# Preparing one batch ahead of an attention stage and the other three inside its turns, with operands read in place

## The chip, the cores and the metric

The kernel runs on one core of a Trainium2 chip. The metric is device time in microseconds (us) from launch to the last output; the time of before is the median of three runs.

## The reference, cut to what matters

The input is `x` of 4 batches, 1024 tokens and 128 channels in float32. Two layers follow each other.

```python
xn = _layernorm(x)
x = x + L0_attn(xn) + L0_ffn(xn)      # causal attention, 16 heads of 64, keys and values by a latent of 128
                                      # FFN with blocks of 16 quantised to FP4: gate, up, silu, down
xn = _layernorm(x)
x = x + L1_attn(xn) + L1_ffn(xn)      # 16 heads of 8 with a relative bias; FFN 128 -> 512 -> 128, ternary weights, gelu

def fp4_quant_dequant(x):             # blocks of 16 along the last dimension
    scale = max(max(abs(xb)) / 6.0, 1e-12)
    return GRID[searchsorted(MID, abs(xb / scale))] * sign(xb) * scale
```

## The kernel before

The work is three blocks in a row, and each block begins when every engine has ended the one before it. The opening (block A) loads tokens and weights, normalises and quantises all four batches, and leaves for each batch the transposed normalised tokens (`xnT`), the latent (`latT`) and the transposed quantised tokens (`xqT`); it also turns and quantises the weights and makes the rows of the second layer's bias. The first attention (block B) has 32 turns, one for each batch and pair of heads, and each turn also carries one token tile of the FP4 FFN; a turn makes the keys and queries of the next one, and GpSimd copies the next turn's operands into fixed tiles, since TensorE, ScalarE and GpSimd run the turns in a hardware loop. VectorE's turns are written out. A ring of three PSUM slots of two banks, counted by semaphores, orders what TensorE writes and ScalarE and VectorE read. The second layer (block D) begins with normalisation, transposes (`T`), queries (`Q`), keys (`K`) and values (`V`), woven with its FFN, then the second attention.

Of the kernel before, what the change touches and what calls it, by code (L numbers as in the profile page):

```python
# [27 lines left out]
def two_layers(nc, x, w_kv_down, w_kv_up, w_q, w_out, w_gate, w_up, w_down,  # L28
# [11 lines left out]
    with ExitStack() as ctx:  # L40
# [48 lines left out]
        std_ready = sem("std_ready")  # L89


        L0 = ExitStack()
        with L0:
# [9 lines left out]
            causal = s0("causal", [P, 2, P], BF16)  # L103


            A = ExitStack()
            with A:
                sa = lambda name, shape, dt=F32: sb(name, shape, dt, A)
                xn_tok = sa("xn_tok", [P, TILES, C])
# [4 lines left out]
                stat = sa("stat", [P, 6, TILES])  # L114
                blk = sa("blk", [P, 4, T // FP4_BLOCK])
                wkd = sa("wkd", [C, P])
# [32 lines left out]
                ln_step = sem("ln_step")  # L149
                sq_done = sem("sq_done")  # L150
                std_done = sem("std_done")
# [32 lines left out]
                def sqbuf(b):  # L184

                    return [xq_tok, tmp_u, tmp_e, tmp_s][b][:, :].rearrange("p (t c) -> p t c", c=C)

                assert B == 4
                LN_FIRST = 3 * B + 2 * B

# [11 lines left out]
                def _(sp):  # L202
                    for b in range(B):
                        sp.dma_start(x_tok[:, b * TPB:(b + 1) * TPB, :], x_v[:, b * TPB:(b + 1) * TPB, :]).then_inc(x_in[b], 16)
                    sp.dma_start(wkd[:, :], w_kv_down).then_inc(w_in, 16)
# [6 lines left out]
                    sp.dma_start(W2_raw[:, :], W2).then_inc(w1_in, 16)  # L212
                    sp.wait_ge(w_in, 64)
# [64 lines left out]
                @blockA.vector  # L278
                def _(dve):
                    q = [0]  # L280

                    def quantise(b):
                        dve.wait_ge(ln_step, LN_FIRST + 2 * (b + 1))
                        if b:

                            dve.wait_ge(grp_full, group_at["xq", b - 1, 1] + 1)
                        if b == 1:

                            dve.wait_ge(off_act, 6)
                            nc.vector.tensor_tensor(rest[:, :, :], offs[:, :, 0, :], x_part[:, :, 0, :], ALU.subtract).then_inc(rest_step, 1)  # L290
                            nc.vector.tensor_copy(dcol[:, 1:2], offs[:, 0, 0, 0:1]).then_inc(d_step, 1)
                            dve.wait_ge(d_step, 1)
                            nc.vector.tensor_copy(dcol_r[:, 0:1], dcol[:, 1:2]).then_inc(d_step, 1)
                            dve.wait_ge(d_step, 2)
                            nc.vector.tensor_copy(dcol[:, 2:3], dcol_r[:, 0:1].bitcast(F32)).then_inc(d_step, 1)
                            dve.wait_ge(d_step, 3)
                            nc.vector.tensor_tensor(dcol[:, 3:4], dcol[:, 1:2], dcol[:, 2:3], ALU.subtract).then_inc(d_step, 1)
                            dve.wait_ge(flip_step, 2)
                            dve.wait_ge(d_step, 4)
                            for r in range(2):  # L300
                                nc.vector.tensor_scalar(steps_sb[:, r, T:2 * T], ones[0:HEADS, 0:1].broadcast_to([HEADS, T]), dcol[:, 2 + r:3 + r], None, ALU.mult)                                    .then_inc(steps_set, 1)
                        if b == 2:
                            dve.wait_ge(off_act, 7)
                            nc.vector.tensor_tensor(rest[:, :, :], rest[:, :, :], x_part[:, :, 1, :], ALU.subtract).then_inc(rest_step, 1)
                            dve.wait_ge(grp_free, group_at["abs", 0, 0] + 1)
                            nc.vector.tensor_scalar(tscale[:, :], asum[:, :], 1.0 / (F * C), 1e-8, ALU.mult, ALU.max).then_inc(t_scaled, 1)
                            dve.wait_ge(t_scaled, 1)
                            nc.vector.reciprocal(tinv[:, :], tscale[:, :]).then_inc(t_scaled, 1)
                        q[0] = fp4(dve, xn_tok[:, b * TPB:(b + 1) * TPB, :].rearrange("p t c -> p (t c)"), xq_tok[:, :], T // FP4_BLOCK, q[0])
                    layer_norm_vector(nc, dve, x_tok, xn_tok, sqbuf, stat, (B, TPB, C), ln_step, sq_done, std_done, x_in, quantise)  # L310
                    q = q[0]

                    dve.wait_ge(gu_in, 96)
                    q = fp4(dve, wgu_raw[:, :, :].rearrange("p k c -> p (k c)"), wgu_raw[:, :, :].rearrange("p k c -> p (k c)"), 6 * C // FP4_BLOCK, q)
                    q = fp4(dve, wd_raw[:, :], wd_raw[:, :], I // FP4_BLOCK, q)

                @blockA.scalar
                def _(act):
# [9 lines left out]
                    layer_norm_scalar(nc, act, xn_tok, sqbuf, stat, eps_col, (B, TPB, C), ln_step, sq_done, std_done)  # L328
                    act.wait_ge(w1_in, 96)
                    for i, (junk, w) in enumerate(((ta, W1_raw), (tb, W2_raw))):  # L330
                        nc.scalar.activation(junk[:, :], w[:, :], ACT.Abs, accum_out=absum[:, i:i + 1]).then_inc(abs_done, 1)
                    for g, (kind, b, h) in enumerate(groups):
                        bank = banks[g % 8]
                        at = b * T + h * BANK
                        if (kind, b, h) in (("xn", 1, 0), ("xn", 2, 0)):
                            act.wait_ge(rest_step, b)
                            nc.scalar.activation(x_part[:, :, b, :], rest[:, :, :], ACT.Copy).then_inc(off_act, 1)
# [25 lines left out]
                        elif kind in ("gate", "up"):  # L363
                            o = 0 if kind == "gate" else I
                            nc.scalar.activation(wguT[:, o:o + I], bank[:, 0:I], ACT.Copy).then_inc(grp_free, 1)
                        else:
                            dst = {"xn": xnT, "lat": latT, "xq": xqT}[kind]
                            nc.scalar.activation(dst[:, at:at + BANK], bank, ACT.Copy).then_inc(grp_free, 1)

                @blockA.tensor  # L370
                def _(pe):
                    pe.wait_ge(pool_ready, 3)
                    for g, (kind, b, h) in enumerate(groups):
# [6 lines left out]
                        elif kind == "w4":  # L380
                            pe.wait_ge(w_in, 64)
# [10 lines left out]
                        elif kind == "xn":  # L392

                            pe.wait_ge(ln_step, LN_FIRST + 2 * (b + 1))
                            for j in range(4):
                                last = nc.tensor.transpose(bank[:, j * P:(j + 1) * P], xn_tok[:, b * TPB + 4 * h + j, :], ident[:, :])
                        elif kind == "lat":

                            pe.wait_ge(grp_free, g - 1)
# [6 lines left out]
                        elif kind in ("gate", "up"):  # L406
                            pe.wait_ge(q_step, FP4_OPS * (B + 1))
                            for j, (o, n) in enumerate(IC):
                                last = nc.tensor.transpose(bank[:, o:o + n], wgu_raw[0:n, (0 if kind == "gate" else 3) + j, :], ident[0:n, 0:n])
                        else:  # L410
                            pe.wait_ge(q_step, FP4_OPS * (B + 2))
# [6 lines left out]
            with Bx:  # L418
                sB = lambda name, shape, dt=F32: sb(name, shape, dt, Bx)
                PT_BUFS = 4  # L420
                wq_s, wk_s, wv_s, wo_s = (sB(n, [P, P]) for n in ("wq_s", "wk_s", "wv_s", "wo_s"))
                lat_s = sB("lat_s", [P, T])
                xn_s = sB("xn_s", [P, T])
                xq_s = sB("xq_s", [P, P])
# [20 lines left out]
                above = sB("above", [P, F])  # L445
                below = sB("below", [P, F])
                six = sB("six", [P, 6])
                t_step = sem("ternary_step")
# [5 lines left out]
                staged_in = sem("staged_in")  # L454
                staged_out = sem("staged_out")
# [30 lines left out]

                def freed(eng, it, n):

                    eng.wait_ge(free[n % RING], FREE0 + it * PER + n // RING + 1)

                def filled(eng, it, n):

                    eng.wait_ge(full[n % RING], FULL0 + it * PER + n // RING + 1)
# [67 lines left out]

                blockB = Bx.enter_context(nc.Block())

                @blockB.gpsimd
                def _(pool):

                    def stage_in(b, g, it):
                        nc.gpsimd.tensor_copy(wk_s[:, :], wkv_all[:, ds(g * P, P)])
                        nc.gpsimd.tensor_copy(wq_s[:, :], wq_all[:, ds(g * P, P)])
                        nc.gpsimd.tensor_copy(lat_s[:, :], latT[:, ds(b * T, T)])  # L570
# [4 lines left out]
                    def stage_out(g):  # L575
                        nc.gpsimd.tensor_copy(wo_s[:, :], wo_all[:, ds(g, 1), :].rearrange("p a c -> p (a c)")).then_inc(staged_out, 1)
# [1243 lines left out]
```

## Time and profile before

| what | before |
| --- | --- |
| median of 3 runs | 2330.8 us (2328.78 to 2331.32) |
| the profiled execution's own time | 2329.29 us |
| its span | 2327.4 us |
| TensorE busy | 2166.9 us, 93% of the span |
| VectorE busy | 1676.7 us, 72% |
| ScalarE busy | 1368.0 us, 59% |
| GpSimd busy | 152.1 us, 7% |
| TensorE busy, 0 to 100 us of the span | 42.62 us |
| TensorE busy, 480 to 960 us (first attention) | 459.29 us |
| TensorE busy, 1380 to 1400 us (between the blocks) | 12.35 us |

Busy time is a mean over stages with different limits; a change in one stage is read from that stage, from the wait that ends last there. In the rows of a timeline below, each line gives the start in us, the duration in us (of all its merged instructions), the engine, the source line, the operation, what it writes and reads, and the number of instructions; a bracket gives idle time just before it on its engine and what ended that. PE is TensorE, PEld its weight load, DVE VectorE, ACT ScalarE, POOL GpSimd, SP the queue of transfers.

### The profile page before, as it was taken

How to read it: one execution, taken by the hardware profiler on the slowest of the kernel's cores; microseconds unless marked ns; L12 is line 12 of the kernel's file. 1: busy time of each engine (PE TensorE's matmuls, PEld its weight loads, DVE VectorE, ACT ScalarE, POOL GpSimd, SP SyncE). 2: the span in 40 equal slices, each digit the busy share in tenths (PEclk: the TensorE clock that was granted, in tenths of full speed). 3: DMA queues.
4: the chain of work that ended last, by engine and by line, in shares of the span. 5: the costliest groups of instructions: out<-in, count | busy, mean ns of one | idle time of the engine just before them, and what ended most of it. 6: DMA issues, size and time to landing. Idle time of an engine off the chain costs nothing. (4 is left out here: it accounts for less than half of the span.)

```text
span 2327.4 us, 47308 instructions
## 1 busy us (share of the span) xinstructions
PE 2166.9 (93%) x19395; PEld 1342.4 (58%) x19395; DVE 1676.7 (72%) x2110; ACT 1368.0 (59%) x2161; POOL 152.1 (7%) x285
## 2 busy tenths in 40 slices
PE   3599999999999999999999989999999999999998
PEld 2467666666667666666667656544444444444444
DVE  8677777777777777777777764777777777777770
ACT  4456555565656555565656544266666666666666
POOL 2301001010101001010101000200000000000000
PEclk8799999999999999999999999999999999999999
DMA  3100000000000000000000019311111111110000
GB/s 106 14 0 0 0 0 0 0 0 0 0 0 0 0 0 0 0 0 0 0 0 0 0 17 225 68 20 20 20 20 29 20 28 35 23 20 20 11 2 10
DMA packets 41105, 41.24 MB, mean 18 GB/s; under 512 B 21345, under 2 KB 33601, under 8 KB 40866
## 3 DMA queue, kind: packets, MB, share of 16 engines
q1 hardware_dynamic: 39842, 39.05, 8.0%
q8 instruction: 78, 1.28, 0.2%
q10 hardware_dynamic: 1152, 0.64, 0.1%
q14 instruction: 33, 0.27, 0.0%
HBM read 27.71 MB, written 11.70 MB: 17 GB/s over the span
## 5 line engine op out<-in xcount | busy, mean ns | idle before, releaser
L1576 DVE TENSOR_REDUCE nm_half<-slot 128x2 f32<-128x1024 f32 x512 | 606.4, 1221 | 163.1 <-PE slot L1357 118.0
L1559 ACT ACTIVATE pT<-slot 128x1024 f32<-128x1024 f32 x512 | 505.7, 1026 | 269.2 <-PE slot L1466 214.7
L848 ACT ACTIVATE prob<-slot,negmax 128x1024 f32<-128x1024 f32 (+6 forms) x448 | 316.8, 718 | 214.4 <-DVE negmax L906 139.0
L682 PE MATMUL slot<-k_hl,q_hl 64*128 64x512 f32 (+3 forms) x2560 | 355.7, 358 | 57.7 <-ACT prob L848 55.3
L682 PEld LDWEIGHTS slot<-k_hl,q_hl 64*128 64x128 f32 x2560 | 252.6, 185 | 101.7 <-ACT prob L848 74.9
L717 PEld LDWEIGHTS slot<-ident,prob 128*128 128x128 f32 x2304 | 254.1, 141 | 87.9 <-issue 61.9
L717 PE MATMUL slot<-ident,prob 128*128 128x128 f32 x2304 | 288.3, 275 | 0.0
L729 PE MATMUL yspace<-probT,v_sb 128*64 128x512 f32 (+3 forms) x1536 | 275.9, 494 | 0.0
L559 DVE COPY probT<-slot 128x768 f32<-128x768 f32 (+1 forms) x192 | 166.8, 869 | 150.4 <-PE slot L717 147.6
L1432 PE MATMUL yspace<-pT,v 128*32 128x512 f32 x2048 | 267.0, 603 | 1.6 <-ACT y_raw L1546 0.8
L829 ACT ACTIVATE probT<-slot 128x1024 f32<-128x1024 f32 x192 | 170.0, 886 | 143.7 <-PE slot L717 122.1
L1460 PE MATMUL slot<-qs,ks 49*128 49x512 f32 x1024 | 240.3, 471 | 15.1 <-DVE nm_half L1576 7.5
L1352 PE MATMUL slot<-ks,qs 48*128 48x512 f32 x1024 | 241.5, 471 | 11.0 <-DVE nm_half L1576 8.0
L906 DVE TENSOR_REDUCE negmax<-slot 128x1 f32<-128x1024 f32 (+2 forms) x192 | 191.9, 1041 | 78.3 <-PE slot L705 78.3
L1352 PEld LDWEIGHTS slot<-ks,qs 48*128 48x128 f32 x1024 | 95.9, 184 | 152.5 <-DVE nm_half L1576 85.6
L1460 PEld LDWEIGHTS slot<-qs,ks 49*128 49x128 f32 x1024 | 95.6, 184 | 133.8 <-DVE nm_half L1576 59.3
L729 PEld LDWEIGHTS yspace<-probT,v_sb 128*64 128x64 f32 x1536 | 96.7, 136 | 112.8 <-issue 92.0
L1466 PE MATMUL slot<-band,flipb 64*128 64x176 bf16 (+4 forms) x3456 | 161.4, 226 | 0.0
L1466 PEld LDWEIGHTS slot<-band,flipb 64*128 64x128 bf16 x3456 | 106.3, 95 | 49.3 <-issue 35.4
L682 PE MATMUL yspace<-k_hl,q_hl 64*128 64x512 f32 (+2 forms) x512 | 109.8, 353 | 0.0
L903 DVE TENSOR_REDUCE negmax<-slot 128x2 f32<-128x1024 f32 (+3 forms) x128 | 96.9, 798 | 0.0
L848 ACT ACTIVATION_READ_ACCUMULATOR prob<-slot,negmax 128x1 f32 x448 | 90.3, 202 | 0.0
(234 smaller groups left out, 2512.5 us busy)
## 6 DMA issues: line engine op xcount, KB each, us to landing
qs<-q_hi SPq DMA_DIRECT2D x64, 64.0 KB
qs<-q_lo SPq DMA_DIRECT2D x64, 64.0 KB
ks<-k_hi SPq DMA_DIRECT2D x64, 64.0 KB
ks<-k_lo SPq DMA_DIRECT2D x64, 64.0 KB
x_tok<-in_L_attn_x_dram SPq DMA_DIRECT2D x4, 512.0 KB, 7.8
q_hi<-qk_out SPq DMA_DIRECT2D x4, 512.0 KB, 4.3
q_lo<-qk_out SPq DMA_DIRECT2D x4, 512.0 KB, 6.0
k_hi<-qk_out SPq DMA_DIRECT2D x4, 512.0 KB, 6.5
```

The costliest lines, as they stand in the source:

```text
L682: nc.tensor.matmul(own_ps[a][:, o:o + m], q_hl[hq][own, i * P:(i + 1) * P], k_hl[hk][own, o:o + m], start=(k == 0), stop=(k == 3 and o + m ...
L717: last = nc.tensor.transpose(ps[:, a * BANK + j * P:a * BANK + (j + 1) * P], prob[a][:, p_at(4 * c + j, kt)], ident[:, :])
L729: last = nc.tensor.matmul(ybank[c][a * HS:(a + 1) * HS, j0:BANK], v_sb[:, kt, a * HS:(a + 1) * HS], probT[m % PT_BUFS][:, a, j0:BANK], sta ...
L829: copy_probT(act, it, m, lambda out, src: nc.scalar.activation(out, src, ACT.Copy))
L848: last = nc.scalar.activation(prob[a][:, p_at(i, 0, w)], ps[:, o:o + w], ACT.Exp, bias=negmax[:, i, a:a + 1], accum_out=sums[:, i, a:a + 1])
L906: nc.vector.tensor_reduce(negmax[:, i, a:a + 1], ps[:, 0:w], AX.X, ALU.max, negate=True).then_inc(neg_ready, 1)
L1352: last_ = nc.tensor.matmul(ps[:, a * BANK:(a + 1) * BANK], qs[s][own, p, i * P:(i + 1) * P], ks[s][own, p, h * BANK:(h + 1) * BANK], start ...
L1432: last_ = nc.tensor.matmul(ymain[32 * j:32 * j + 32, :], v4[g % 2][:, kt, j, :], pT[j // 2][m % PT_DEEP][:, j % 2, :], start=(kt == 0), st ...
L1460: last_ = nc.tensor.matmul(ps[:, a * BANK:(a + 1) * BANK], ks[s][own, hp, kt * P:(kt + 1) * P], qs[s][own, hp, c * BANK:(c + 1) * BANK], s ...
L1466: last_ = nc.tensor.matmul(ps[:, a * BANK + o:a * BANK + o + w], flipb[own, f, :], band[own, f, 2 * g + hp, part, x:x + w], start=False, s ...
L1559: nc.scalar.activation(pT[hp][m % PT_DEEP][:, :, :], slot[at["x", n] % RING][:, :].rearrange("p (j t) -> p j t", t=BANK), ACT.Exp)\
L1576: nc.vector.tensor_reduce(nm_half[:, h, :, p * TPB + i], slot[pos % RING][:, :].rearrange("p (a t) -> p a t", t=BANK), AX.X, ALU.max, nega ...
```

## The change

The opening now loads batch 0 first, normalises it from `bn_stats` moments, and quantises and transposes that batch alone; the moments of the other 24 token tiles are taken at the opening's end. The other three batches follow as six halves of 512 tokens: VectorE normalises and quantises a half in four portions within the two turns ahead of turn 4j+2, and in that turn TensorE turns it (eight transposes), ScalarE copies it out, and TensorE multiplies its latent. The hardware loops of TensorE and ScalarE become 32 written-out turns, and TensorE reads its operands at constant addresses where they lie, so GpSimd's copies go. In the last turn the places of the next keys and queries are taken by the normalisation and the transposes of the second layer's first batch. The transfers of some of the second layer's constants move into the opening.

```diff
-                groups = [("bias", 0, 0), ("bias", 1, 0), ("w4", 0, 0), ("w1", 0, 0), ("w2", 0, 0)]
-                for b in range(B):
-                    groups += [("xn", b, 0), ("xn", b, 1), ("lat", b, 0), ("lat", b, 1), ("xq", b, 0), ("xq", b, 1)]
-                    if b == 0:
-                        groups += [("abs", 0, 0)]
-                groups += [("gate", 0, 0), ("up", 0, 0), ("down", 0, 0)]
+                groups = [("bias", 0, 0), ("bias", 1, 0), ("xn", 0, 0), ("xn", 0, 1), ("lat", 0, 0), ("lat", 0, 1), ("w4", 0, 0), ("w1", 0, 0), ("w2", 0, 0),
+                          ("xq", 0, 0), ("xq", 0, 1), ("abs", 0, 0), ("gate", 0, 0), ("up", 0, 0), ("down", 0, 0)]
...
                 @blockA.sync
                 def _(sp):
-                    for b in range(B):
+                    def tokens(b):
                         sp.dma_start(x_tok[:, b * TPB:(b + 1) * TPB, :], x_v[:, b * TPB:(b + 1) * TPB, :]).then_inc(x_in[b], 16)
+                    tokens(0)
                     sp.dma_start(wkd[:, :], w_kv_down).then_inc(w_in, 16)
...
                     sp.dma_start(W2_raw[:, :], W2).then_inc(w1_in, 16)
+                    for b in range(1, B):
+                        tokens(b)
...
                 @blockA.vector
                 def _(dve):
...
-                    layer_norm_vector(nc, dve, x_tok, xn_tok, sqbuf, stat, (B, TPB, C), ln_step, sq_done, std_done, x_in, quantise)
...
+                    def first_moments(b):
+                        own = range(b * TPB, (b + 1) * TPB)
+                        dve.wait_ge(x_in[b], 16)
+                        for t in own:
+                            op = nc.vector.bn_stats(sixes0[:, t, :], x_tok[:, t, :])
+                        op.then_inc(m0_step, 1)
+                        dve.wait_ge(m0_step, 2 * b + 1)
+                        for t in own:
+                            op = nc.vector.bn_aggr(moments0[:, t, :], sixes0[:, t, :])
+                        op.then_inc(m0_step, 1)
+                    first_moments(0)
+                    dve.wait_ge(std0_done, 1)
+                    nc.vector.reciprocal(rstd0[:, 0:TPB], std0[:, 0:TPB]).then_inc(r0_set, 1)
+                    dve.wait_ge(r0_set, 1)
+                    for t in range(TPB):
+                        op = nc.vector.tensor_scalar(xn_tok[:, t, :], x_tok[:, t, :], moments0[:, t, 0:1], rstd0[:, t:t + 1], ALU.subtract, ALU.mult)
+                    op.then_inc(xn0_set, 1)
+                    dve.wait_ge(xn0_set, 1)
+                    q = fp4(dve, xn_tok[:, :, :].rearrange("p t c -> p (t c)"), xq_tok[:, :], T // FP4_BLOCK, 0)
...
                     dve.wait_ge(gu_in, 96)
                     q = fp4(dve, wgu_raw[:, :, :].rearrange("p k c -> p (k c)"), wgu_raw[:, :, :].rearrange("p k c -> p (k c)"), 6 * C // FP4_BLOCK, q)
...
                     q = fp4(dve, wd_raw[:, :], wd_raw[:, :], I // FP4_BLOCK, q)
+                    for b in range(1, B):
+                        first_moments(b)
+                    dve.wait_ge(std0_done, 2)
+                    nc.vector.reciprocal(rstd0[:, TPB:TILES], std0[:, TPB:TILES]).then_inc(r0_set, 1)
+                    dve.wait_ge(r0_set, 2)
...
                 def _(act):
...
-                    layer_norm_scalar(nc, act, xn_tok, sqbuf, stat, eps_col, (B, TPB, C), ln_step, sq_done, std_done)
...
+                    act.wait_ge(m0_step, 2)
+                    nc.scalar.activation(std0[:, 0:TPB], moments0[:, 0:TPB, 1], ACT.Sqrt, bias=eps_col[:, 0:1]).then_inc(std0_done, 1)
...
+                    act.wait_ge(m0_step, 2 * B)
+                    nc.scalar.activation(std0[:, TPB:TILES], moments0[:, TPB:TILES, 1], ACT.Sqrt, bias=eps_col[:, 0:1]).then_inc(std0_done, 1)
+                    act.wait_ge(cb_in, 64)
+                    nc.scalar.activation(bqk[:, 0:1], bqk[:, 0:1], ACT.Copy, scale=HD1 ** -0.5).then_inc(bq_scaled, 1)
...
+                PREP_TURNS = [4 * j + 2 for j in range(PREPS)]
+                PREP_AT = TQ
...
+                def lap(it, n):
+                    return it * PER + sum(x < it for x in PREP_TURNS) + n // RING + (1 if it in PREP_TURNS and n >= PREP_AT else 0)
...
                 def turns(eng, body):
-                    with eng.Fori(0, B) as b:
-                        with eng.Fori(0, PAIRS) as g:
-                            body(b, g, b * PAIRS + g)
+                    for it in range(TURNS):
+                        body(it // PAIRS, it % PAIRS, it)
...
+                def prep_ops(dve, j):
+                    nb = BANK // FP4_BLOCK
+                    v = lambda a: a.rearrange("p (k j) -> p k j", j=FP4_BLOCK)
+                    wide = lambda a: a.unsqueeze(2).broadcast_to([P, nb, FP4_BLOCK])
+                    u, e = above, below
+                    def normal():
+                        if j:
+                            prep_filled(dve, j - 1, 0)
+                            prep_filled(dve, j - 1, 1)
+                        else:
+                            dve.wait_ge(t_step, 10)
+                        for k in range(4):
+                            t = TPB + 4 * j + k
+                            op = nc.vector.tensor_scalar(xn_half[:, k, :], x_tok[:, t, :], moments0[:, t, 0:1], rstd0[:, t:t + 1], ALU.subtract, ALU.mult)
+                        op.then_inc(prep_step, 1)
...
+                    amax, scale, rs, inv = (qblk[:, r, :] for r in range(4))
+                    fp4_steps(dve, v(xn_half[:, :, :].rearrange("p t c -> p (t c)")), v(u), v(u), e, u, u, v(u),
+                              amax, scale, rs, inv, wide, prep_step, lambda k: j * PREP_OPS + 1 + k, ops)
...
-                    stage_in(0, 0, 0)
-                    stage_out(0)
...
-                    with pool.Fori(0, PAIRS - 1) as g:
-                        next_turn(0, g + 1, g + 1)
-                    with pool.Fori(0, B - 1) as b:
...
                     def next_keys(it):
-                        pe.wait_ge(staged_in, it + 2)
+                        b, g = (it + 1) // PAIRS, (it + 1) % PAIRS
...
                         ps = claim(it, TK)
+                        if it == TURNS - 1:
...
+                            pe.nop().then_inc(full[TK % RING], 1)
+                            pe.nop().then_inc(free[TK % RING], 1)
+                            return
                         for h in range(2):
-                            last = nc.tensor.matmul(ps[:, h * BANK:(h + 1) * BANK], wk_s[:, :], lat_s[:, h * BANK:(h + 1) * BANK], start=True, stop=True)
+                            last = nc.tensor.matmul(ps[:, h * BANK:(h + 1) * BANK], wkv_all[:, g * P:(g + 1) * P], latT[:, b * T + h * BANK:b * T + (h + 1) * BANK],
+                                                    start=True, stop=True)
                         last.then_inc(full[TK % RING], 1)
...
                     def next_queries(it):
+                        b, g = (it + 1) // PAIRS, (it + 1) % PAIRS
+                        if it == TURNS - 1:
+                            pe.wait_ge(xn_set, 1)
                         ps = claim(it, TQ)
+                        if it == TURNS - 1:
+                            for t in range(TPB):
+                                last = nc.tensor.transpose(ps[:, t * P:(t + 1) * P], xn_early[:, t * C:(t + 1) * C], ident[:, :])
+                            last.then_inc(full[TQ % RING], 1)
+                            return
                         for h in range(2):
-                            last = nc.tensor.matmul(ps[:, h * BANK:(h + 1) * BANK], wq_s[:, :], xn_s[:, h * BANK:(h + 1) * BANK], start=True, stop=True)
+                            last = nc.tensor.matmul(ps[:, h * BANK:(h + 1) * BANK], wq_all[:, g * P:(g + 1) * P], xnT[:, b * T + h * BANK:b * T + (h + 1) * BANK],
+                                                    start=True, stop=True)
                         last.then_inc(full[TQ % RING], 1)
...
+                        def prep_turned(j, r):
+                            pe.wait_ge(prep_step, j * PREP_OPS + (1 if r == 0 else PREP_OPS))
+                            pe.wait_ge(free[r], FREE0 + prep_lap(j))
+                            for k in range(4):
+                                src = xn_half[:, k, :] if r == 0 else above[:, k * C:(k + 1) * C]
+                                last = nc.tensor.transpose(slot[r][:, k * P:(k + 1) * P], src, ident[:, :])
+                            last.then_inc(full[r], 1)
+                        def prep_latent(j):
+                            prep_freed(pe, j, 0)
+                            pe.wait_ge(free[2], FREE0 + prep_lap(j))
+                            o = T + j * BANK
+                            nc.tensor.matmul(slot[2][:, 0:BANK], wkd[:, :], xnT[:, o:o + BANK], start=True, stop=True).then_inc(full[2], 1)
...
                         turned(11)
                         hidden()
+                        if it in PREP_TURNS:
+                            prep_turned(PREP_TURNS.index(it), 0)
+                            prep_turned(PREP_TURNS.index(it), 1)
                         for m in (9, 10, 11):
                             product(m)
+                        if it in PREP_TURNS:
+                            prep_latent(PREP_TURNS.index(it))
                         next_queries(it)
                         down()
...
-                        next_high(it, TK, k_hl)
+                        if it < TURNS - 1:
+                            next_high(it, TK, k_hl)
+                        else:
+                            known = (B - 1) * TPB
+                            act.wait_ge(moment_step, 2 * known)
+                            nc.scalar.activation(std2[:, 0:known], moments[:, 0:known, 1], ACT.Sqrt, bias=eps_col[:, 0:1]).then_inc(std_ready, 1)
...
                         hidden()
-                        next_high(it, TQ, q_hl)
+                        if it in PREP_TURNS:
+                            j = PREP_TURNS.index(it)
+                            for r, dst in enumerate((xnT, xqT, latT)):
+                                prep_filled(act, j, r)
+                                o = T + j * BANK
+                                nc.scalar.activation(dst[:, o:o + BANK], slot[r][:, 0:BANK], ACT.Copy).then_inc(free[r], 1)
+                        if it < TURNS - 1:
+                            next_high(it, TQ, q_hl)
+                        else:
+                            filled(act, it, TQ)
+                            frees(nc.scalar.activation(xnT[:, 0:T], slot[TQ % RING][:, :], ACT.Copy), TQ)
                     turns(act, body)
-                    known = (B - 1) * TPB
-                    act.wait_ge(moment_step, 2 * known)
-                    nc.scalar.activation(std2[:, 0:known], moments[:, 0:known, 1], ACT.Sqrt, bias=eps_col[:, 0:1]).then_inc(std_ready, 1)
...
+                    def prep(it, place):
+                        for j, turn in enumerate(PREP_TURNS):
+                            ops = prep_ops(dve, j)
+                            if it in (turn - 2, turn - 1):
+                                first, last = ((0, 1), (1, 5), (5, 8), (8, PREP_OPS))[2 * (it - turn + 2) + place]
+                                for k in range(first, last):
+                                    ops[k]()
...
                         ffn(0, 2)
+                        if it == TURNS - 1:
+                            freed(dve, it - 1, TO)
...
                         ffn(8, 9)
-                        next_low(it, 0, TK, k_hl)
+                        if it < TURNS - 1:
+                            next_low(it, 0, TK, k_hl)
+                        else:
+                            dve.wait_ge(t_step, 10)
+                            dve.wait_ge(std_ready, 1)
+                            known = slice(0, (B - 1) * TPB)
+                            nc.vector.reciprocal(rstd2[:, known], std2[:, known]).then_inc(rstd_set, 1)
+                            dve.wait_ge(rstd_set, 1)
+                            for t in range(TPB):
+                                op = nc.vector.tensor_scalar(xn_early[:, t * C:(t + 1) * C], x_tok[:, t, :], moments[:, t, 0:1], rstd2[:, t:t + 1], ALU.subtract, ALU.mult)
+                            op.then_inc(xn_set, 1)
...
                             moments_of(finished)
+                        prep(it, 0)
                         filled(dve, it, TDN)
                         xt = x_tok[:, ds(it, 1), :].rearrange("p a c -> p (a c)")
...
-                        next_low(it, 1, TQ, q_hl)
+                        if it < TURNS - 1:
+                            next_low(it, 1, TQ, q_hl)
...
                         nc.vector.tensor_tensor(xt, slot[TO % RING][:, :].rearrange("p (t c) -> p t c", c=C), xt, ALU.add)\
                             .then_inc(free[TO % RING], 1)
+                        prep(it, 1)
...
-                CT = [("T", 0), ("Q", 0), ("K", 0), ("T", 1), ("V", 0), ("Q", 1), ("K", 1), ("T", 2), ("V", 1), ("Q", 2), ("K", 2), ("T", 3), ("V", 2),
+                CT = [("Q", 0), ("K", 0), ("T", 1), ("V", 0), ("Q", 1), ("K", 1), ("T", 2), ("V", 1), ("Q", 2), ("K", 2), ("T", 3), ("V", 2),
...
-                    with nc.allow_non_contiguous_dma(reason="a bias to one value a partition, once"):
-                        sp.dma_start(bqk[:, 0:1], bq1.unsqueeze(1)).then_inc(cb_in, 16)
-                        sp.dma_start(bqk[:, 1:2], bk1.unsqueeze(1)).then_inc(cb_in, 16)
-                        sp.dma_start(b1_col[:, :], b1.rearrange("(k p) -> p k", p=P)).then_inc(cb_in, 16)
-                    sp.dma_start(bv_row[:, :], bv1.unsqueeze(0).broadcast_to([P, C])).then_inc(cb_in, 16)
-                    sp.dma_start(bsum[:, 0, :], bo1.unsqueeze(0).broadcast_to([P, C])).then_inc(cb_in, 16)
-                    sp.dma_start(bsum[:, 1, :], b2.unsqueeze(0).broadcast_to([P, C])).then_inc(cb_in, 16)
+                    sp.dma_start(bsum[:, 0, :], bo1.unsqueeze(0).broadcast_to([P, C])).then_inc(bsum_in, 16)
+                    sp.dma_start(bsum[:, 1, :], b2.unsqueeze(0).broadcast_to([P, C])).then_inc(bsum_in, 16)
...
-                    act.wait_ge(cb_in, 96)
-                    nc.scalar.activation(bqk[:, 0:1], bqk[:, 0:1], ACT.Copy, scale=HD1 ** -0.5).then_inc(bq_scaled, 1)
...
-                            if (kind, b) == ("Q", 0):
-                                act.wait_ge(bq_scaled, 1)
...
-                    inverse(1, slice(0, (B - 1) * TPB))
-                    normal(0)
...
-                    dve.wait_ge(bq_scaled, 1)
```

The rest of the diff adapts tile declarations and semaphore counts, replaces the other staged operands in the same way, and deletes the old layer-norm helpers.

## Rows read from the trace of the kernel before

**Rows 1.** Timeline of the opening, core 0: batch 0, gate weights, first attention matmul.

```profile
23.90 1.22 DVE L1762 TENSOR_REDUCE blk<-xn_tok 128x64 f32<-128x1024 f32 x1
...
70.95 0.95 DVE L1762 TENSOR_REDUCE blk<-wgu_raw 128x48 f32<-128x768 f32 x1
...
87.20 3.64 PE L628 MATMUL slot<-lat_s,wk_s 128*128 128x512 f32 x4 [3.88 <-POOL xq_s L573]
```

**Rows 2.** Timeline of a turn's end and the next one's start, batch 3.

```profile
1299.11 1.98 PE L634 MATMUL slot<-xn_s,wq_s 128*128 128x512 f32 x4
...
1305.73 3.35 DVE L906 TENSOR_REDUCE negmax<-slot 128x1 f32<-128x1024 f32 x3 [0.92 <-PE slot L705]
...
1308.25 1.19 PE L682 MATMUL slot<-k_hl,q_hl 64*128 64x512 f32 x8 [0.74 <-ACT prob L848]
```

**Rows 3.** Timeline of the second layer's start: first queries, a batch's transposes.

```profile
1393.74 5.73 PE L1311 MATMUL slot<-xnT,w4T 128*128 128x512 f32 x8 [3.45 <-ACT xnT L1502]
...
1409.89 1.04 PE L1303 MATMUL slot<-ident,xn_tok 128*128 128x128 f32 x8
```

More of the change, by code:

```diff
@@ L89, in two_layers @@
         std_ready = sem("std_ready")
+        b1_col = sb("b1_col", [P, FC])
+        bqk = sb("bqk", [P, 2])
+        bv_row = sb("bv_row", [P, C])
+        rstd2 = sb("rstd2", [P, TILES])
+        cb_in = sem("cb_in")
+        bq_scaled = sem("bq_scaled")
+        rstd_set = sem("rstd_set")
+        xn_set = sem("xn_set")
         L0 = ExitStack()
@@ L212, in _ @@
                     sp.dma_start(W2_raw[:, :], W2).then_inc(w1_in, 16)
+                    for b in range(1, B):
+                        tokens(b)
+                    with nc.allow_non_contiguous_dma(reason="a bias to one value a partition, once"):
+                        sp.dma_start(bqk[:, 0:1], bq1.unsqueeze(1)).then_inc(cb_in, 16)
+                        sp.dma_start(bqk[:, 1:2], bk1.unsqueeze(1)).then_inc(cb_in, 16)
+                        sp.dma_start(b1_col[:, :], b1.rearrange("(k p) -> p k", p=P)).then_inc(cb_in, 16)
+                    sp.dma_start(bv_row[:, :], bv1.unsqueeze(0).broadcast_to([P, C])).then_inc(cb_in, 16)
                     sp.wait_ge(w_in, 64)
@@ L334, in _ @@
                         at = b * T + h * BANK
-                        if (kind, b, h) in (("xn", 1, 0), ("xn", 2, 0)):
-                            act.wait_ge(rest_step, b)
-                            nc.scalar.activation(x_part[:, :, b, :], rest[:, :, :], ACT.Copy).then_inc(off_act, 1)
+                        if kind in ("gate", "down"):
+                            part = 1 if kind == "gate" else 2
+                            act.wait_ge(rest_step, part)
+                            nc.scalar.activation(x_part[:, :, part, :], rest[:, :, :], ACT.Copy).then_inc(off_act, 1)
+                        if kind == "w4":
+                            act.wait_ge(w1_in, 96)
+                            for i, (junk, w) in enumerate(((ta, W1_raw), (tb, W2_raw))):
+                                nc.scalar.activation(junk[:, :], w[:, :], ACT.Abs, accum_out=absum[:, i:i + 1]).then_inc(abs_done, 1)
                         act.wait_ge(grp_full, g + 1)
@@ L646, in values @@
                             for k in range(TPB):
-                                last = nc.tensor.matmul(ps[:, k * P:(k + 1) * P], lat_s[:, k * P:(k + 1) * P], wv_s[:, :], start=True, stop=True)
+                                last = nc.tensor.matmul(ps[:, k * P:(k + 1) * P], latT[:, b * T + k * P:b * T + (k + 1) * P], wkv_all[:, HD + g * P:HD + (g + 1) * P],
+                                                        start=True, stop=True)
                             last.then_inc(full[TV % RING], 1)
@@ L763, in project @@
                                 for t in range(4 * c, 4 * c + 4):
-                                    last = nc.tensor.matmul(ps[:, t * P:(t + 1) * P], y_sb[:, t * P:(t + 1) * P], wo_s[:, :], start=True, stop=True)
+                                    last = nc.tensor.matmul(ps[:, t * P:(t + 1) * P], y_sb[:, t * P:(t + 1) * P], wo_all[:, g, :], start=True, stop=True)
                             last.then_inc(full[TO % RING], 1)
@@ L1322, in up @@
                     def up(t, f):
-                        if f == 0 and t % 2 == 0:
+                        if f == 0 and t % 2 == 0 and t:
                             ring_freed(pe, 0, c_at["T", t // 2])
@@ L1648, in _ @@
                     normal(3)
-                    for kind, b in CT[3:]:
+                    for kind, b in CT[2:]:
                         if kind == "V":
```

200 lines of the change are left out of this document (67 added, 133 removed).

## The prediction

> VectorE's chain bounds the opening; the attention turns are bound by TensorE, with short waits on ScalarE.
>
> Opening [rows 1]: quantising starts at 23.90 us with batch 0 and reaches the gate weights at 70.95; attention's first matmul starts at 87.20. With one batch normalised from moments, I put the first quantising at about 11.5 and the gate weights at about 23.5, since one quantiser pass is near 8.7 us and the small bias steps take 3. The rest up to 84 stays, 24 moment tiles and a root add some 9 us, the end of the saved step rows perhaps 2, and 3 us of staging copies go. The first attention matmul should come near 48: about 39 us saved.
>
> Given back [rows 2, 3]: each of six half batches puts eight transposes (1.04 us) and half a two-bank product (1.98 / 2) on TensorE, 2.0 us each, 12 us in all. VectorE has 0.92 us idle ahead of a turn's first maxima, and the new operations there take about 1.4 us in one turn and 2.1 in the next. The excess, some 1.7 us a half, lands in TensorE's wait on the first exponentials, which already stands at 0.74: about 10 us.
>
> Stage boundary [rows 3]: the first query product of the second layer waits until 1393.74 for transposed operands and then runs at a low clock. With the operands made in the last turn it could start near 1386; since the row loads that follow hang on a serial queue of transfers, I count 6 of those 8 us, and 1 for the dropped keys. Operands read in place were copied off the path, so the turns themselves gain nothing.
>
> Sum: -39 + 22 - 7 = -24 us.
>
> The strongest way to a slower kernel is that the 32 unrolled turns on TensorE and ScalarE issue worse than the loop did, by 1.2 us a turn, which with -24 ends near 2345 us; VectorE's turns are unrolled already and show no such wait.
>
> I predict 2307 us, 2296 to 2320; chances 0.91 faster, 0.03 within 0.2%, 0.06 slower.

## The result, and the profile after

Four executions of each kernel were timed.

| what | before | after |
| --- | --- | --- |
| median | 2330.14 us (2328.78 to 2331.32) | 2304.98 us (2304.65 to 2307.86) |
| ratio of the times | | 0.9897, 95% [0.9884, 0.991] |
| profiled execution's own time, and its span | 2329.29 us, 2327.4 us | 2304.86 us, 2303.1 us |
| first matmul of attention | 87.20 us | 51.88 us |
| residual add that ends turn 0 | 135.31 us | 99.92 us |
| residual add that ends the last turn | 1384.16 us | 1370.90 us |
| first score product of the second layer | 1442.4 us | 1419.6 us |

The kernel is 1.03% faster, and 2304.98 us lies inside the predicted range. The two spans differ by 24.3 us, which falls into four stretches: the opening is 35.4 us shorter (135.31 - 99.92), the 31 turn intervals from the end of turn 0 to the end of the last turn are 22.1 us longer (1248.85 us before, 1270.98 after), the way from there to the second layer's first score product is 9.5 us shorter (58.2 and 48.7), and the second layer ends 1.5 us sooner, at its last projection. That projection ran for 3.43 us before, with a granted clock of 0.57, and for 2.05 us after, with a granted clock of 1.00:

```profile
2319.04 3.43 PE L1391 MATMUL slot<-w4T,y_T 128*128 128x128 f32 x16 [1.11 <-ACT y_T L1550]
```

```profile
2296.02 2.05 PE L1497 MATMUL slot<-w4T,y_T 128*128 128x128 f32 x16 [1.11 <-ACT y_T L1652]
```

The change is not what brings this. The kernel before with nothing but its turns written out (experiment 1) also took 2.05 us there, and two variants of the kernel after (experiments 3 and 6) took 3.62 and 3.54.

Busy time of the engines, from the page of the kernel after:

```profile
PE 2154.1 (94%) x19387; PEld 1347.6 (59%) x19387; DVE 1670.4 (73%) x2208; ACT 1319.2 (57%) x2121; POOL 47.5 (2%) x61
```

GpSimd lost its copies, 152.1 us to 47.5, and ScalarE 48.8 us; neither set the pace of a turn, and the turns did not become shorter for it.

The opening, from the timeline of the kernel after. These lines answer to [rows 1]:

```profile
9.64 4.55 DVE L304 TENSOR_SCALAR xn_tok<-x_tok,moments,rstd 128x128 f32<-128x128 f32 x8
14.23 1.22 DVE L1813 TENSOR_REDUCE blk<-xn_tok 128x64 f32<-128x1024 f32 x1
...
25.89 0.93 DVE L1813 TENSOR_REDUCE blk<-wgu_raw 128x48 f32<-128x768 f32 x1
...
38.54 8.90 SPq L236 DMA_DIRECT2D step_rows<-steps_sb  x16
...
45.22 0.30 DVE L338 RECIPROCAL rstd<-std 128x24 f32<-128x24 f32 x1 [0.38 <-ACT std L397]
50.80 2.00 POOL L645 TENSOR_SCALAR xn_early<-W1T,tinv 128x512 f32<-128x512 f32 x1 [35.46 <-SPq L450]
...
51.88 3.37 PE L679 MATMUL slot<-latT,wkv_all 128*128 128x512 f32 x4 [12.65 <-ACTq L887]
```

Quantising starts at 14.23 instead of 23.90 and reaches the gate weights at 25.89 instead of 70.95. VectorE's last operation ends at 45.52. The block still doesn't end there: GpSimd, which has been idle for 35 us, is released by SyncE's queue at 50.80. SyncE issues the 16 stores of the saved step rows from 38.54 to 47.44 us and then waits for them to land, as the profile's waits of SyncE in the first 55 us say (line, what it waited for, us in total, times, longest):

```profile
SPq L239 <- DMA step_rows<-steps_sb: 2.8, 1, 2.8
```

A prepared turn, an ordinary one, and the new work on TensorE, from the timeline after. These answer to [rows 2]:

```profile
141.69 0.68 DVE L1820 TENSOR_TENSOR xn_early<-xn_early 128x512 f32<-128x512 f32 x1
142.40 0.69 DVE L1821 TENSOR_TENSOR xn_early<-xn_early 128x512 f32<-128x512 f32 x1
143.13 0.69 DVE L1822 TENSOR_TENSOR xn_early<-xn_early,qblk 128x512 f32<-128x512 f32 x1
143.74 3.35 DVE L1009 TENSOR_REDUCE negmax<-slot 128x1 f32<-128x1024 f32 x3
146.25 1.20 PE L745 MATMUL slot<-k_hl,q_hl 64*128 64x512 f32 x8 [1.58 <-ACT prob L930]
...
391.07 3.35 DVE L1009 TENSOR_REDUCE negmax<-slot 128x1 f32<-128x1024 f32 x3 [1.11 <-PE slot L768]
393.59 1.19 PE L745 MATMUL slot<-k_hl,q_hl 64*128 64x512 f32 x8 [0.72 <-ACT prob L930]
...
505.97 0.60 PE L803 MATMUL slot<-ident,xn_half 128*128 128x128 f32 x4
506.41 0.63 PE L803 MATMUL slot<-ident,xn_early 128*128 128x128 f32 x4
...
508.42 1.13 PE L810 MATMUL slot<-xnT,wkd 128*128 128x512 f32 x2
```

The last line is the half's one product, its latent, which the trace shows as two matmuls. A half has two portions of VectorE's work that stand behind a turn's residual add, ahead of the next maxima: one in the turn ahead of the prepared one, one in the prepared turn itself. With the second of them the maxima start 3.20 us after the residual add at 140.54 instead of 2.33 us (391.07 - 388.74), and TensorE waits 1.58 us for the first exponentials instead of 0.72. Windows from one residual add to the next (bounds, length, busy time and instructions of PE, PEld, DVE, ACT and POOL, granted clock, DMA share, GB/s) of the kernel after:

```profile
140.54:183.64 43.10, 40.39 (x319) 29.24 (x319) 30.86 (x44) 24.25 (x49) 0.00 (x0) 1.00 0.00 1
388.74:429.21 40.47, 38.61 (x309) 27.86 (x309) 30.36 (x46) 22.68 (x46) 0.00 (x0) 1.00 0.01 1
...
469.80:513.80 44.00, 41.78 (x320) 30.62 (x319) 31.28 (x46) 24.24 (x49) 0.00 (x0) 0.96 0.00 1
```

A prepared turn is 2.63 us longer than an ordinary one: TensorE is busy 1.78 us longer (40.39 and 38.61), and 0.86 is the longer wait. The third window is the prepared turn in which the granted clock fell for a while to its lower level, which cost 0.8 us more. The turn ahead of a prepared one, which holds the first portion, took 40.63 us for 40.47.

The boundary between the layers, from the timeline after. These answer to [rows 3]:

```profile
1367.80 0.60 PE L691 MATMUL slot<-ident,xn_early 128*128 128x128 f32 x4
...
1370.90 1.22 DVE L1084 TENSOR_TENSOR x_tok<-slot,x_tok 128x1024 f32<-128x1024 f32 x1 [1.43 <-PE slot L841]
...
1372.53 2.14 DVE L1716 TENSOR_SCALAR xn_tok<-x_tok,moments,rstd 128x128 f32<-128x128 f32 x8 [0.41 <-PEq L450]
1373.04 3.67 PE L1417 MATMUL slot<-xnT,w4T 128*128 128x512 f32 x8 [2.18 <-DVEq L1673]
...
1376.55 1.04 PE L1408 MATMUL slot<-ident,xn_tok 128*128 128x128 f32 x8
```

Two more rows of the timeline before belong beside them:

```profile
1384.16 1.23 DVE L966 TENSOR_TENSOR x_tok<-slot,x_tok 128x1024 f32<-128x1024 f32 x1 [0.17 <-PE slot L764]
...
1392.57 0.20 ACT L1520 ACTIVATE bqk<-bqk 128x1 f32<-128x1 f32 x1 [8.22 <-DMA bsum<-in_L_ffn_b_dram]
```

The first query product came 9.58 us after the last residual add (1393.74 - 1384.16) and now comes 2.14 us after it. From its start to that of the next transposes, 5.57 us became 3.51. From the first score product on, nothing is won or lost: to the second layer's first copied probabilities it is 61.1 us in both traces.

### The profile page after: what moved, and what is told of

Its sections match the earlier page's. It is cut to its first block and busy times, and to the rows that moved or that the text cites. A ratio compares the mean times of both kernels' runs of the same rounds, so it can differ in the third digit from the quotient of the medians.

```text
span 2303.1 us, 45467 instructions
## 1 busy us (share of the span) xinstructions
PE 2154.1 (94%) x19387; PEld 1347.6 (59%) x19387; DVE 1670.4 (73%) x2208; ACT 1319.2 (57%) x2121; POOL 47.5 (2%) x61
## 5 line engine op out<-in xcount | busy, mean ns | idle before, releaser
L745 PEld LDWEIGHTS slot<-k_hl,q_hl 64*128 64x128 f32 x2560 | 261.4, 186 | 106.6 <-ACT prob L930 79.8
```

Source lines behind the costliest of these rows:

```text
L745: nc.tensor.matmul(own_ps[a][:, o:o + m], q_hl[hq][own, i * P:(i + 1) * P], k_hl[hk][own, o:o + m], start=(k == 0), stop=(k == 3 and o + m ...
```

## The experiments

The ratios are to the kernel before, which took 2330.09 us beside experiments 1 to 4 and 2330.92 beside 5 and 6; the kernel after took 2304.98 beside 2330.14. "The adds" are the residual adds that end the 32 turns.

### 1. The kernel before, with its turns written out

```diff
-                    with eng.Fori(0, B) as b:
-                        with eng.Fori(0, PAIRS) as g:
-                            body(b, g, b * PAIRS + g)
+                    for it in range(TURNS):
+                        body(it // PAIRS, it % PAIRS, it)
```

> The kernel before, with the turns of TensorE and ScalarE written out and nothing else changed (GpSimd still copies the operands). In the trace after, an ordinary turn takes 40.46 us where it took 40.29 before. Theory: the written-out form costs the 0.17 us, in the waits that TensorE carries at a turn's first product. Then a turn here takes 40.46 us and the kernel 31 x 0.17 = 5.3 us more than before, about 2335. Rival: reading the operands in place, out of larger tiles, costs it. Then a turn stays at 40.29 us and the time at 2330. The rival of the prediction, 1.2 us a turn, would give 2368.

Measured: 2334.64 us (2332.81 to 2336.74) beside 2330.09 for the kernel before, ratio 1.002 [1.001, 1.0029]. The residual adds of the 32 turns, by their source line (count, duration in ns, first and last start), stand in the kernel before and in this one as

```profile
L966 DVE TENSOR_TENSOR x_tok<-slot,x_tok x32: 1223/1224/1225, 135.3 to 1384.2; 128x1024 f32<-128x1024 f32 x32
```

```profile
L965 DVE TENSOR_TENSOR x_tok<-slot,x_tok x32: 1224/1225/1227, 137.7 to 1392.2; 128x1024 f32<-128x1024 f32 x32
```

That is 1254.5 us for 31 intervals instead of 1248.9, 5.6 us more: 40.47 us a turn for 40.29, 0.18 us each. Where they sit, the timelines of one turn's start show. In the loop the score products' weights were being loaded 0.11 us before the residual add started; written out, they start 0.06 us after it, with an idle of 0.28 us that nothing else in the profile explains:

```profile
336.64 1.45 PEld L682 LDWEIGHTS slot<-k_hl,q_hl 64*128 64x128 f32 x14
...
336.75 1.22 DVE L966 TENSOR_TENSOR x_tok<-slot,x_tok 128x1024 f32<-128x1024 f32 x1 [0.17 <-PE slot L764]
```

```profile
218.69 1.23 DVE L965 TENSOR_TENSOR x_tok<-slot,x_tok 128x1024 f32<-128x1024 f32 x1 [0.17 <-PE slot L763]
218.75 1.71 PEld L681 LDWEIGHTS slot<-k_hl,q_hl 64*128 64x128 f32 x16 [0.28 <-issue]
```

The kernel after has the same gap (140.60, 0.28 of idle, at a turn start) and the same 40.47 us. So the written-out form costs 0.18 us a turn, and reading the operands in place, which this run doesn't have, neither costs nor gives anything. What in the written-out form makes TensorE idle for these 0.28 us was not isolated; this run writes out TensorE's and ScalarE's turns together.

### 2. The change without the six halves

```diff
-                PREP_TURNS = [4 * j + 2 for j in range(PREPS)]
+                PREP_TURNS = []
...
-                        b, g = (it + 1) // PAIRS, (it + 1) % PAIRS
+                        b, g = 0, (it + 1) % PAIRS
```

> The kernel after, with the six half batches left out altogether; batches 1 to 3 take batch 0's transposed tokens and latents in their place, so every turn has its own products but none has a half's work. Theory from the trace: a half costs 1.78 us of TensorE in its turn and 1.04 us of VectorE's delay of the first maxima in two turns, and one dip of the clock costs 0.8, so 6 x 2.82 + 0.8 = 17.7 us go and the time is about 2287. As the prediction had it, 22 us go, 2283. Rival: only TensorE's work counts and VectorE's delay is made up later in the turn: 6 x 1.78 = 10.7 us go, 2294.

The run leaves out the transposes, quantising and latents of batches 1 to 3; all turns read batch 0's.

Measured: 2292.51 us (2290.02 to 2292.85), ratio 0.9839 [0.9822, 0.9855]. The same adds, in the kernel after and in this one:

```profile
L1084 DVE TENSOR_TENSOR x_tok<-slot,x_tok x32: 1223/1224/1225, 99.9 to 1370.9; 128x1024 f32<-128x1024 f32 x32
```

```profile
L1084 DVE TENSOR_TENSOR x_tok<-slot,x_tok x32: 1224/1225/1225, 100.0 to 1353.5; 128x1024 f32<-128x1024 f32 x32
```

The turns took 40.47 us, but the last 39.39; the 31 intervals are 17.5 us shorter than with the halves, where the theory had 17.7. This is the halves' whole price. The median alone would not have said so: it fell by 12.5 us, to a time nearer to the 2294 of the rival than to the 2287 of the theory. The trace decides. In the profiled execution, at 2290.02 us the fastest of the four, the second layer ran 2.4 us longer than in the kernel after, with a granted clock of 0.98 between 1400 and 1500 us; the other executions took up to 2.8 us more, and no trace shows where.

### 3. The step rows on two queues

```diff
-                        for r in range(2):
-                            sp.dma_start(step_rows[:, TPB * r + j, :], steps_sb[:, r, o:o + T].bitcast(F32)).then_inc(steps_saved, 16)
+                        sp.dma_start(step_rows[:, j, :], steps_sb[:, 0, o:o + T].bitcast(F32)).then_inc(steps_saved, 16)
...
+                        act.dma_start(step_rows[:, TPB + j, :], steps_sb[:, 1, o:o + T].bitcast(F32)).then_inc(steps_saved, 16)
```

> The kernel after, with the sixteen stores of step rows at the opening's end shared between the queues of SyncE and ScalarE, eight each. Theory: the serial queue of these stores sets the end of the opening (VectorE's last instruction ends at 45.5 us, the first matmul of attention comes at 51.9), so with half as many on it the opening ends some 4 us earlier, the first matmul is near 48 and the time about 2301. Rival: the end hangs on something else (the last bytes' landing, ScalarE, the barrier): the first matmul stays near 51.9 and the time at 2305.

Measured: 2309.3 us (2306.71 to 2310.53), ratio 0.9909 [0.9892, 0.9925], and the first matmul did not move. Timeline of this run, with both queues' issues:

```profile
38.54 7.08 SPq L235 DMA_DIRECT2D step_rows<-steps_sb  x8
...
39.64 7.79 ACTq L398 DMA_DIRECT2D step_rows<-steps_sb  x7
...
51.84 3.75 PE L682 MATMUL slot<-latT,wkv_all 128*128 128x512 f32 x4 [12.61 <-ACTq L890]
```

Windows (the last two columns are the DMA engines' share and GB/s) of the kernel after, and then of this run:

```profile
40.00:46.00 6.00, 0.00 (x0) 0.00 (x0) 5.07 (x40) 0.41 (x2) 0.00 (x0) 0.50 0.98 105
```

```profile
40.00:46.00 6.00, 0.00 (x0) 0.00 (x0) 4.78 (x39) 0.00 (x0) 0.00 (x0) 0.50 0.99 105
```

The DMA engines were full at 105 GB/s with one queue already, so the second one brought nothing: it is their work on these stores, not the issuing, that set the end. (Full is not a rate in bytes: over the first 12 us of the kernel after, loads moved 286 GB/s at a share of 0.85.) The Trainium skill, "DMA: Bandwidth & Descriptors", section "Rules for kernel authors", says that spreading transfers over issuing engines saves sequencer time only, since all use the same 16 DMA engines; this run agrees. (The 3.8 us between this run's span and that of the kernel after are mostly two spells of lower clock: the query products at the boundary took 5.31 us for 3.67, and the last projection 3.62 for 2.05. Turn 0 ended 0.6 us later.)

### 4. The last turn as before

The last turn makes its dropped keys and queries again, and the second layer normalises and transposes batch 0 itself; the constants are still loaded early.

```diff
-                        if it < TURNS - 1:
-                            next_high(it, TQ, q_hl)
-                        else:
-                            filled(act, it, TQ)
-                            frees(nc.scalar.activation(xnT[:, 0:T], slot[TQ % RING][:, :], ACT.Copy), TQ)
+                        next_high(it, TQ, q_hl)
...
+                    inverse(1, slice(0, (B - 1) * TPB))
+                    normal(0)
                     normal(1)
```

> The kernel after, with the last turn put back: it makes keys and queries that nobody uses, and the second layer's first batch is normalised and turned in the next block, as before; the constants are still loaded in the opening. Theory: the operands made in the last turn bring most of the 9.5 us that the boundary gained, by an earlier first query product and by a clock that stays high, so the time rises by about 8 us, to 2313. Rival: the wait for the constants held the boundary, and their early load brings nearly all of it: the time rises by 2 us or less, 2307.

Measured: 2316.41 us (2313.85 to 2317.8), ratio 0.9943 [0.9926, 0.9959]. Timeline of this run at the boundary:

```profile
1372.53 1.22 DVE L1051 TENSOR_TENSOR x_tok<-slot,x_tok 128x1024 f32<-128x1024 f32 x1 [0.17 <-PE slot L828]
...
1379.78 5.36 PE L1385 MATMUL slot<-xnT,w4T 128*128 128x512 f32 x8 [1.11 <-ACT xnT L1576]
```

The first query product comes 7.25 us after the last add, and the first score product at 1428.0, 55.5 us after it. Before it was 58.2, and in the kernel after it is 48.7: the constants loaded early bring 2.7 us and the prepared operands 6.8. Part of the 2.7 is clock: the query products took 5.36 us here and 5.73 before. The last turn took 40.47 us instead of 39.41, so the dropped products bring 1.1 more. These 7.9 us stand against 11.4 between the medians and 9.0 between the spans; the rest was not accounted for.

### 5. The second portions left out on VectorE

```diff
+                                if place and (first == 8 or j):
+                                    dve.engine_nop().then_inc(prep_step, last - first)
+                                    continue
```

> The kernel after, with the portions of a half that VectorE runs after a turn's last addition left out (the block scales of halves 1 to 5, which take half 0's, and the last three steps of every quantisation); the portions ahead of that addition, and all of TensorE's and ScalarE's work for the halves, stay. Theory: these portions delay a turn's first maxima, and TensorE's wait on the first exponentials grows by 0.18 us in one turn and 0.86 in the next. Then the prepared turn falls from 43.10 us to about 42.25, the one before it from 40.63 to 40.46, and the kernel gets 5 x 0.18 + 6 x 0.86 = 6 us faster than after, up to 1 us more with a dip of the clock, about 2298.5. Rival: all of the prepared turn's extra 2.64 us is TensorE's own work: the turns stay at 43.1 us and the time at 2305.

Measured: 2300.56 us (2298.2 to 2301.57), ratio 0.9873 [0.9856, 0.9889]. Timeline of this run, the place that waited 1.58 us:

```profile
145.47 1.20 PE L745 MATMUL slot<-k_hl,q_hl 64*128 64x512 f32 x8 [0.72 <-ACT prob L930]
```

The adds go from 100.0 to 1364.1 us, 6.9 us less than in the kernel after; prepared turns took 42.24 us and no low clock appeared in them. So 1.8 us of a half is TensorE's own work, and VectorE's place ahead of the maxima is the remainder: the 6.9 us, in which one spell of low clock (0.8 us) is counted and the first portion of the first half, which stayed, is not. The median fell by 4.4 us only, less than the 6 to 7 expected; the profiled execution, 2298.2 us, by 6.7.

### 6. Half of the step rows stored after the opening

The eight rows of the second kind lie in a tile of their own, and are stored and awaited in the next block.

```diff
-                            sp.dma_start(step_rows[:, TPB * r + j, :], steps_sb[:, r, o:o + T].bitcast(F32)).then_inc(steps_saved, 16)
+                        sp.dma_start(step_rows[:, j, :], steps_sb[0][:, o:o + T].bitcast(F32)).then_inc(steps_saved, 16)
...
+                @blockB.sync
+                def _(sp):
+                        sp.dma_start(step_rows[:, TPB + j, :], steps_lo[:, o:o + T].bitcast(F32)).then_inc(lo_saved, 16)
```

> The kernel after, with eight of the sixteen stores of step rows issued and awaited in the next block, from a tile of their own that outlives the opening. Theory, after the shared queues brought nothing: the 1 MB of rows at some 105 GB/s, with all DMA engines busy, sets the end of the opening. With half of it there the rows land near 45.5 us, VectorE's last instruction (45.5) is level with them, the first matmul of attention comes near 47 where it was at 51.9, and the time is about 2300.5. Rival: something at the change of blocks other than the rows' bytes holds the first matmul: it stays near 51.9 and the time at 2305.

Measured: 2305.47 us (2303.14 to 2305.68), ratio 0.9889 [0.9873, 0.9906], no different from the change as it is. Timeline of this run:

```profile
47.16 3.75 PE L687 MATMUL slot<-latT,wkv_all 128*128 128x512 f32 x4 [7.94 <-ACTq L895]
...
50.70 3.05 PE L703 MATMUL slot<-xnT,wq_all 128*128 128x512 f32 x4
...
56.33 3.68 PE L753 MATMUL slot<-k_hl,q_hl 64*128 64x512 f32 x16 [2.58 <-DVEq L985]
```

The same products in the kernel after:

```profile
55.08 1.88 PE L695 MATMUL slot<-xnT,wq_all 128*128 128x512 f32 x4
```

Windows around the first products (the column before the DMA share is the granted clock) of this run and of the kernel after:

```profile
50.00:53.00 3.00, 3.00 (x5) 1.20 (x4) 0.99 (x1) 1.02 (x1) 2.76 (x4) 0.50 0.59 63
...
56.00:59.00 3.00, 2.67 (x14) 2.46 (x16) 0.07 (x1) 0.12 (x1) 2.92 (x3) 0.58 0.02 5
```

```profile
55.00:58.00 3.00, 1.96 (x5) 0.57 (x3) 1.22 (x1) 2.02 (x2) 2.84 (x3) 1.00 0.00 0
```

The first matmul came 4.7 us sooner, so the stores do set the opening's end. But turn 0 ended only 1.6 us sooner (98.28 for 99.92): the query products and the first score products of turn 0 fell on the lower clock level. These 1.6 us were lost again to the clock elsewhere in the profiled execution: two prepared turns, at 44.02 us each, had a spell of low clock instead of one, and the last projection took 3.54 us for 2.05.

## Why the prediction was right, and where its terms were off

**The main cause of the outcome.** The opening prepares one batch instead of four, and attention starts 35.3 us sooner (51.88 for 87.20 us). From the first quantising to the gate weights VectorE took 47.1 us before and 11.7 after, since three batches no longer stand there. The 9.7 us won ahead of that, with batch 0 loaded first and normalised from moments, were lost again behind it. The rest of the three batches' work came back into the attention turns for half its price: with these six pieces of 512 tokens (half batches) left out, the 31 intervals from the end of the first turn to the end of the last were 17.5 us shorter. The other terms are 5.5 us lost because the turns are written out, 0.9 won in the last turn, and 9.5 won between the layers: -35.4 + 17.5 + 5.5 - 0.9 - 9.5 = -22.8 us. Another 1.5 us at the end of the kernel is a difference of clock, in which the change has no part. That makes the measured -24.3 us of the spans.

**The step from the opening: -39 forecast, -35.4 measured.** VectorE's end was read rightly. It was forecast to reach the gate weights at 23.5 us and reached them 2.4 us later, at 25.89; normalising eight tiles took 4.55 us, 2.4 more than the same operations at the layer boundary. What followed was shorter than forecast (the moments of the other 24 tiles with their root took 7.4 us for 9), so VectorE was done at 45.52 us, where the forecast's terms put it. The miss was the end of the saved step rows, put down as "perhaps 2" us. The block ended 5.3 us after VectorE, with these stores: the DMA engines had been full at about 105 GB/s since 40 us. Splitting the stores over two queues left the first matmul at 51.84 us; storing half of them after the opening brought it to 47.16, next to the 48 of the forecast.

**The step from the half batches: 12 us on TensorE and 10 on VectorE forecast, 17.5 in all measured.** TensorE's part was 6 x 1.78 = 10.7 us. VectorE's was 6 x (0.86 + 0.18) = 6.2 us in place of 10: the mechanism was the one named, new operations ahead of the first maxima that lengthen TensorE's wait on the first exponentials, from 0.72 to 1.58 us. With the later of the two portions left out, the wait was back at 0.72. The operations themselves took 1.41 and 2.05 us, as forecast (1.4 and 2.1). The excess was over-sized because VectorE's idle time ahead of a turn's first maxima, which the new operations fill first, was read as 0.92 us and is 1.11 in the kernel after; that makes 2.3 of the 3.8 us, and the other 1.5 were not traced. It is longer because the score products start later in the written-out form (next point): the kernel before with its turns written out had 1.09 us there. A spell of low clock in one of the six turns added 0.8.

**The step that failed: "the turns themselves gain nothing".** An ordinary turn loses 0.18 us, 5.5 us over the stage. The kernel before, with nothing changed but its turns written out, took 40.47 us a turn for 40.29, and 2334.64 us for 2330.09. It is about a seventh of the 1.2 us that the forecast named as the strongest way to a slower kernel, in the same place. The reason it gave against that, that VectorE's turns were written out already and showed no such wait, says nothing of TensorE, whose first score product waits 0.28 us at each turn's start once its turns are written out. Why it does was not isolated.

The Trainium skill, "Runtime: NRT & Kernel Launch", section "Instruction fetch mechanics", says that a taken branch to a target outside the fetched pages stalls, and gives this as one reason why kernels prefer full unrolling where possible. The measurement here decides the other way: the loop was the quicker form, by 0.18 us a turn, and at the start of a turn its trace shows no idle time ahead of the score products.

**The step from the boundary: -7 forecast, -10.4 measured.** The operands prepared in the last turn brought 6.8 us, near the 6 forecast, and the dropped products 1.1 of the 1 forecast (0.9 against the shorter turns of the kernel before). Both are known from putting the last turn back: 55.5 us from the last residual add to the second layer's first score product for 48.7, and 40.47 us for the turn. Not counted was that constants loaded in the opening are no longer loaded at the boundary. In the kernel before ScalarE sat 8.22 us waiting for the last of six loads and made the transposed operands only then. With the last turn put back and the constants still loaded early, the way to the first score product was 2.7 us shorter than in the kernel before, some of it clock. The fear that the loads of rows for the second layer, which wait on one queue, would take back a part of the gain did not come true: they start 2.4 us after the last add where it was 4.4, as the six loads ahead of them became two.

**So the sum, -24 us for -24.3, was right by luck.** An opening too good by 3.6 us and the 5.5 of the written-out turns, put at nothing, stood against 4.5 too many for the halves, 3.4 too few at the boundary, and 1.5 us of clock. The direction was safe all the same: no error of a term came near the 12 us by which the opening alone outweighs everything that was given back (35.4 against 17.5 + 5.5).

## What to carry to other kernels

Work that holds up a start can be spread over a stage bound by another engine, but count its price per place: here 1.8 us on the engine that bounds the stage and 1.0 us of waits for each of six pieces, in all half of what it had cost at the start (17.5 us for 35.4). When a block ends with a barrier, look for the queue that ends last once the longest engine has been shortened: stores that had been covered set the end of this opening. And a loop that is written out because its turns differ is a change of its own; time it alone, on the kernel before.

## What the runs showed of the hardware

Stores from 16 partitions, 64 KB each, filled the DMA engines (share 0.98 to 1.00) at 105 GB/s, whether one queue or two issued them. In the first 12 us of the same kernel, loads moved 286 GB/s at a share of 0.85.

A sooner start gave little back. With the first matmul at 47.16 us instead of 51.88, four query products took 3.05 us instead of 1.88 at a granted clock of 0.50, the lower of the two levels (1.2 of 2.4 GHz), and after a rise (0.99 between 53 and 56 us, in which TensorE was busy for 0.76 us) the clock was 0.58 between 56 and 59 us; of 4.7 us won, 1.6 were left at the end of turn 0. At the boundary, too, eight query products took from 3.67 us (granted clock 1.00) to 5.73 (0.63) by the clock they met.

The same eight operations of VectorE, 128x128 from SBUF with two per-partition scalars, took 4.55 us in the opening and 2.14 at the boundary. In the opening GpSimd was busy all that time, with selects, fills and a scaling, and the DMA engines moved 346 GB/s. The transfers alone don't do it: in the kernel before the same eight operations took 2.13 us from 1401.98 us on, beside 404 GB/s and with GpSimd idle. No run took GpSimd's work away, so the cause stays open.
